# A two-layer graph kernel: zero stores placed anew, an early scatter, and one-hot rows of two units by one comparison

## The diff under test

The zero stores: four tiles instead of six go first on ScalarE's queue, then twelve, one (before: two) for each stage refill, on SyncE's, and nine are issued by ScalarE inside the first three tiles of the build, from a buffer of zeros read four times. The load of `x` waits until the first records' numbers are there. GpSimd scatters 128 rows of zeros into an unused table ahead of its first real scatter. VectorE makes `ohs` and `ohd` of two units by one `tensor_tensor` comparison with broadcast operands, and the weighted one by `scalar_tensor_tensor`, with a semaphore of its own.

```diff
-        ohd = sb("ohd", [P, 4, P])
-        ohs = sb("ohs", [P, 4, P])
+        ohp = sb("ohp", [P, 4, 2, P])
+        ohs, ohd = ohp[:, :, 0, :], ohp[:, :, 1, :]
...
-        iotaF = sb("iotaF", [P, P])
-        iotaD = sb("iotaD", [P, P])
+        iotaP = sb("iotaP", [P, 2, P])
+        iotaF, iotaD = iotaP[:, 0, :], iotaP[:, 1, :]
...
-        ZFIRST, ZMID, MIDDLE = 6, 15, 8
+        ZFIRST, ZMID, ZLATE, MIDDLE = 4, 10, 16, 8
...
+        ZERO_AT = (5, 13, 21)
...
+        def zero_more(eng, t):
+
+            at = records[t * P * TC:(t + 1) * P * TC, :].rearrange("(p j) r -> p (j r)", p=P)
+            eng.dma_start(at.rearrange("p (a r) -> p a r", a=4),
+                          zeros[:, 0:TC * REC // 4].unsqueeze(1).broadcast_to([P, 4, TC * REC // 4])).then_inc(zeros_rest, 16)
...
-                    for t in range(zeroed, min(T, zeroed + 2)):
-                        zero_tile(sp, t, zeros_mid if t < ZMID else zeros_rest)
-                    zeroed = min(T, zeroed + 2)
+                    zero_tile(sp, zeroed, zeros_mid if zeroed < ZMID else zeros_late)
+                    zeroed += 1
...
+            pool.iota(slotI[:, 0, :], [[0, 1]], base=0, channel_multiplier=1).then_inc(warm_rows, 1)
+            pool.wait_ge(zeros_set, 1)
+            pool.wait_ge(warm_rows, 1)
+            pool.indirect_dma_start(
+                out=table[:, :], out_offset=bass.IndirectOffsetOnAxis(ap=slotI[:, 0, :], axis=0),
+                in_=zeros[:, 0:D], in_offset=None).then_inc(warm_done, 16)
+            pool.wait_ge(warm_done, 16)
+
             pool.wait_ge(zeros_first, 16 * ZFIRST)
...
             for t in range(ZFIRST):
                 zero_tile(act, t, zeros_first)
+            act.wait_ge(pads_set, 2)
+            act.wait_ge(first_meta, 1)
             act.dma_start(x_sb[:, 1:T, :], x[NR:N, :].rearrange("(t p) f -> p t f", p=P)).then_inc(x_in, 16)
-            act.wait_ge(pads_set, 2)
...
+                        if isinstance(q, int) and q == 0 and m < 3 and j in ZERO_AT:
+                            zero_more(act, ZLATE + m * len(ZERO_AT) + ZERO_AT.index(j))
...
-                    dve.wait_ge(built, q * (NREC * TC) + (u + 1))
-                    dve.tensor_scalar(ohd[:, s, :], iotaD[:, :], r[:, DE + 3:DE + 4], None, ALU.is_equal)
-                    ins = dve.tensor_scalar(ohs[:, s, :], iotaF[:, :], r[:, DE + 2:DE + 3], None, ALU.is_equal)
-                    if j in WEIGHED:
-                        ins = dve.tensor_scalar(ohw[:, s, :], iotaF[:, :], r[:, DE + 2:DE + 3], r[:, DE + 1:DE + 2],
-                                                ALU.is_equal, ALU.mult)
-                    ins.then_inc(ohd_ready, 1)
-
-                AHEAD = 3
+                    dve.wait_ge(built, q * (NREC * TC) + (u + 2))
+                    dve.tensor_tensor(ohp[:, s:s + 2, :, :], iotaP[:, :, :].unsqueeze(1).broadcast_to([P, 2, 2, P]),
+                                      rec[:, m, j:j + 2, DE + 2:DE + 4].unsqueeze(3).broadcast_to([P, 2, 2, P]),
+                                      ALU.is_equal).then_inc(ohd_ready, 2)
+                    for k in range(2):
+                        if j + k in WEIGHED:
+                            r = rec[:, m, j + k, :]
+                            dve.scalar_tensor_tensor(out=ohw[:, s + k, :], in0=iotaF[:, :], scalar=r[:, DE + 2:DE + 3],
+                                                     in1=r[:, DE + 1:DE + 2].broadcast_to([P, P]), op0=ALU.is_equal,
+                                                     op1=ALU.mult).then_inc(ohw_made, 1)
+
+                AHEAD = 2
```

More of the change, by code:

```diff
@@ L161, in build_graph_layers @@
         first_meta = sem("first_meta")
+        warm_rows = sem("warm_rows")
+        warm_done = sem("warm_done")
         pads_set = sem("pads_set")
@@ L176, in build_graph_layers @@
         zeros_mid = sem("zeros_mid")
+        zeros_late = sem("zeros_late")
         zeros_rest = sem("zeros_rest")
@@ L216, in build_graph_layers @@
         ohw_ready = sem("ohw_ready")
+        ohw_made = sem("ohw_made")
         built = sem("built")
@@ L264, in build_graph_layers @@
         STORES = 4
+        ZERO_AT = (5, 13, 21)
+        assert T == ZLATE + 3 * len(ZERO_AT)
         LOADS = ((0, 6), (6, TC))
@@ L336, in all_zeroed @@
             eng.wait_ge(zeros_mid, 16 * (ZMID - ZFIRST))
-            eng.wait_ge(zeros_rest, 16 * (T - ZMID))
+            eng.wait_ge(zeros_late, 16 * (ZLATE - ZMID))
         @block.sync
@@ L373, in _ @@
                     stage_meta(n + 1, k)
-                    for t in range(zeroed, min(T, zeroed + 2)):
-                        zero_tile(sp, t, zeros_mid if t < ZMID else zeros_rest)
-                    zeroed = min(T, zeroed + 2)
+                    zero_tile(sp, zeroed, zeros_mid if zeroed < ZMID else zeros_late)
+                    zeroed += 1
+            assert zeroed == ZLATE
             sp.wait_ge(pos_ready, 2)
@@ L545, in _ @@
                 scatter_units(FIRST, MIDDLE)
-                pool.wait_ge(zeros_rest, 16 * (T - ZMID))
+                pool.wait_ge(zeros_late, 16 * (ZLATE - ZMID))
+                pool.wait_ge(zeros_rest, 16 * (T - ZLATE))
                 scatter_units(MIDDLE, UNITS - 1)
@@ L891, in chunk @@
                     if j in WEIGHED:
-                        pe.wait_ge(ohd_ready, q * (NREC * TC) + (u + 1))
+                        pe.wait_ge(ohw_made, q * (NREC * len(WEIGHED)) + (m * len(WEIGHED) + WEIGHED.index(j) + 1))
                     else:
@@ L1229, in one_hots @@
                     m, j, s = (u // TC) % NREC, u % TC, u % 4
-                    r = rec[:, m, j, :]
                     if j in (LOADS[0][0], LOADS[1][0]):
@@ L1254, in tile @@
                             add_edges(t - 1, 1 - par, EDGE_ADDS.index(j))
-                        if not (isinstance(q, int) and q == T // NREC and j + AHEAD >= TC):
+                        if j % 2 == 0 and not (isinstance(q, int) and q == T // NREC and j + AHEAD >= TC):
                             one_hots(q, u + AHEAD)
@@ L1281, in add_last @@
                                       ALU.add).then_inc(last_added, 1)
-                for u in range(AHEAD):
-                    one_hots(0, u)
+                one_hots(0, 0)
                 build_tiles(dve, tile)
```

## The computation

```python
row, col = src, dst
h = relu(layernorm(x))
h0 = h @ W_lin + b_lin
msg = h0[col] + (edge_attr @ W_edge + b_edge)
x = x + relu(segment_sum(msg, row))
h = relu(layernorm(x))
# gcn_conv twice, with self loops of weight 1:
#   deg = segment_sum(w, row); norm = rsqrt(deg)[row] * w * rsqrt(deg)[col]
#   out = segment_sum(norm * (h @ W)[col], row) + b
x = x + gcn_conv(relu(gcn_conv(h, W1, b1)), W2, b2)
```

## Baseline

| | |
|---|---|
| profiled execution's own time, its span | 910.87 us, 908.9 us |
| busy: PE, DVE, ACT, POOL | 823.0, 529.5, 474.9, 426.6 us |
| the scatters (L520): first start, last start; shortest, median, longest | 25.8 us, 576.0 us; 867, 959, 4406 ns |
| what POOL waited for before a scatter | issue 119.9 us (393 times), DMA of edge attributes 20.9 us (once), DMA of `metaX` 8.6 us (21 times) |
| 160 to 200 us, busy: PE, DVE, ACT, POOL | 39.66, 37.13, 37.09, 30.85 us (31 scatters) |
| 300 to 400 us, busy: PE, DVE, ACT, POOL | 93.78, 83.68, 83.69, 76.58 us (77 scatters) |
| 400 to 500 us, busy: PE, DVE, ACT, POOL | 86.68, 72.02, 73.53, 76.38 us (78 scatters) |
| 640 us to the end, busy: PE, DVE, ACT, POOL | 262.85, 18.50, 27.48, 0.00 us |
| chain that ended last, by engine | PE 39%, POOL 24%, issue 15%, DMA 11%, DVE 8% |

### One profiled run, no edit

The page is one execution under the profiler, slowest core; times in us unless marked ns, Lnnn a source line. Parts: engine busy times, 40 slices in busy tenths (PEclk is TensorE's granted clock), DMA queues, the critical chain, the costliest instruction groups (busy, mean ns, idle before and its releaser), DMA issues.

```text
span 908.9 us, 19755 instructions
## 1 busy us (share of the span) xinstructions
PE 823.0 (91%) x5447; PEld 618.6 (68%) x5447; DVE 529.5 (58%) x2141; ACT 474.9 (52%) x1903; POOL 426.6 (47%) x431
## 2 busy tenths in 40 slices
PE   5676699999989999888898979998999999999997
PEld 3235488899878988778787868985555556555554
DVE  7988789999879978777777867855000004000002
ACT  1102799999979979777777867862010002000001
POOL 1777767777777777777777777300000000000000
PEclk9855699999989999998888988998999999999999
DMA  8699757476656676655556554465888886888872
GB/s 317 175 358 357 227 154 210 146 197 200 170 160 190 190 184 172 190 175 165 166 165 170 181 152 155 157 217 192 310 305 294 311 310 213 302 311 301 302 262 71
DMA packets 158781, 199.65 MB, mean 220 GB/s; under 512 B 118270, under 2 KB 125357, under 8 KB 152274
## 3 DMA queue, kind: packets, MB, share of 16 engines
q1 hardware_dynamic: 129032, 138.31, 48.2%
q10 hardware_dynamic: 16330, 45.80, 13.7%
q0 software_dynamic: 13312, 14.48, 5.3%
HBM read 118.83 MB, written 78.68 MB: 217 GB/s over the span
## 4 chain that ended last, share of the span: by engine, by line
PE 39%; POOL 24%; issue 15%; DMA 11%; DVE 8%; SPq 3%; POOLq 0%; ACT 0%; DVEq 0%; ACTq 0%
PE acc L986 29%; POOL records L520 24%; DMA records<-stage 6%; DMA stage<-metaX 5%; PE acc L915 1%; PE acc L876 1%; PE acc L792 1%; PE acc L858 1%; DVE arena L1124 1%; PE acc L793 1%; PE acc L920 1%; SPq L358 1%; DVE arena L1063 1%; DVE z_sb L1378 1%; DVE stats L1141 1%
## 5 line engine op out<-in xcount | busy, mean ns | idle before, releaser
L520 POOL DMA_INDIRECT records<-stage x416 | 422.3, 1015 | 149.7 <-issue 119.9
L915 PE MATMUL acc<-ohw,ohd 128*128 128x128 f32 (+1 forms) x1300 | 278.2, 297 | 0.0
L986 PE MATMUL acc<-arena,ohd 128*128 128x447 f32 (+1 forms) x700 | 265.4, 541 | 3.8 <-DVE x_sb L1357 3.8
L676 ACT ACTIVATE arena<-acc 128x256 f32<-128x256 f32 (+1 forms) x625 | 239.4, 383 | 54.2 <-PE acc L920 40.2
L1235 DVE TENSOR_SCALAR ohd<-iotaD,rec 128x128 f32<-128x128 f32 x650 | 203.0, 312 | 82.8 <-PE acc L920 45.0
L920 PE MATMUL acc<-rec,ohs 128*128 128x66 f32 x1300 | 229.6, 260 | 0.0
L986 PEld LDWEIGHTS acc<-arena,ohd 128*128 128x128 f32 x700 | 133.5, 191 | 134.6 <-issue 134.4
L915 PEld LDWEIGHTS acc<-ohw,ohd 128*128 128x128 f32 x1300 | 209.5, 201 | 0.0
L920 PEld LDWEIGHTS acc<-rec,ohs 128*128 128x128 f32 x1300 | 208.0, 202 | 0.3
L630 ACT ACTIVATE ohw<-ohs,rec 128x128 f32<-128x128 f32 x450 | 182.6, 406 | 27.3 <-DVE ohs L1236 27.1
L1236 DVE TENSOR_SCALAR ohs<-iotaF,rec 128x128 f32<-128x128 f32 x650 | 194.8, 300 | 0.3
(11 more groups left out here) (179 smaller groups left out, 448.3 us busy)
## 6 DMA issues: line engine op xcount, KB each, us to landing
arena<-wmat SPq DMA_DIRECT2D x50, 1562.5 KB, 7.1
wmat<-arena ACTq DMA_DIRECT2D x72, 390.5 KB
rec<-records SPq DMA_DIRECT2D x25, 680.0 KB, 4.8
records<-rec SPq DMA_DIRECT2D x19, 884.0 KB, 6.7
stage<-in_edge_attr_dram SPq DMA_DIRECT2D x103, 128.0 KB
wmat<-arena ACTq DMA_DIRECT2D x24, 391.0 KB
records<-stage POOLq DMA_INDIRECT x416
records<-rec ACTq DMA_DIRECT2D x6, 884.0 KB, 8.9
```

Source lines behind the costliest of these rows:

```text
L520: pool.indirect_dma_start(out=records[:, :], out_offset=bass.IndirectOffsetOnAxis(ap=stage[0:n, k, c, REC:ROW].bitcast(I32), axis=0), in_= ...
L676: act.activation(rows[:, par, :, at:at + n], work[j % 2][:, 0:2 * P].rearrange("p (m n) -> p m n", m=2)[:, :, 0:n], ACT.Copy)
L915: pe.matmul(b[:, P:P + n], ohd[:, s, :], ohw[:, s, P - n:P], start=True, stop=(j < TC - 1), skip_group_check=True)
L986: mm = pe.matmul(acc[:, to:to + n], hslot[:, k, :], wslot[:, k, at:at + n], start=first, stop=False, skip_group_check=True)
```

## On the chip

The edit cost 3.4% of the run time.

The changed kernel takes 941.98 us (median of 4 runs, 939.4 to 942.62) against 911.1 us before: a ratio of 1.0335, 95% interval 1.0305 to 1.0364. The profiled execution took 941.48 us, its span is 939.4 us, 30.5 us longer than before.

What follows compares the result with a forecast made beforehand. GpSimd's row of scatters was taken to bound the kernel from 25.8 to 577 us. 911 - 3.4 - 2 - 2 + 34 = 938 us, taken as 936 since some may overlap waits; range 899 to 953 us.

Steps and rivals of the forecast that it cites:

- 7.4 us of savings that were forecast: Whole kernel: 3.4 us from the first scatter, 2 us of waits for `metaX`, 2 us in the last tile.
- GpSimd's scatters bound the kernel before, from 25.8 us on.: GpSimd's row, 25.8 to 577 us: 422.3 us busy and 119.9 us of issue fill all but some 9 us.
- The early scatter saves 3.4 us.: Start of GpSimd's scatters: the early one takes on the first's 4.41 us against 0.96 later, saving 3.4 us.
- Fewer zero stores ahead save 2 us of waits for `metaX`.: GpSimd's waits for `metaX`, 8.6 us in all: fewer zero stores ahead may save 2 us.
- A pair's comparison takes 0.59 to 0.77 us.: VectorE's one-hots: one comparison of 512 elements takes 0.59 to 0.77 us, replacing 1.2 us for a pair.
- It adds 0.10 us to a scatter, 34 us in all.: Scatters beside VectorE's two-operand work: 0.10 us more each, for 350 scatters 34 us.
- The weighted one-hots by `scalar_tensor_tensor` add to it as well.: VectorE, each tile: 8 weighted comparisons of about 0.35 us count in the 11.6 us of added two-operand work.
- 2 us are gained behind the last scatter by a freer VectorE.: Last tile, with no scatters left: VectorE's shorter comparisons may give 2 us.
- The other side: if the comparisons do not hold the scatters up, 903 us, and up to 10 us less.: Build: without a hold on GpSimd, about 903 us, up to 10 less through TensorE; faster by over 1% had chance 0.26.

## Afterwards

### Why the prediction was right, and where its steps were not

The forecast was 936 us, between 899 and 953, as slower; the kernel took 942.0 us against 911.1, by 3.35%. The main cause is the one that it named: a scatter on GpSimd waits while VectorE runs the new comparison of 512 elements, with two operands in SBUF and 0.695 us long, and GpSimd's row of 416 scatters sets the time of the build. The 368 scatters that start behind the flag at 92 us (which tells that the edges are sorted) took 398.6 us instead of 370.7, 27.9 of the 30.5 us that the span grew. In the old kernel the pairs' comparisons alone made 940.0 us. Exchanging only them for four short one-operand ones in each pair, with all other parts of the change left in, brought the last scatter from 605.1 us back to 574.7 us (576.0 before); why that kernel was no faster stands below. That the total came within 6 us is in part luck: 7.4 us of savings that were forecast did not come, and the loss was sized 6 us too high.

What the rows show as the difference is the length of one instruction. Short one-operand comparisons hold a scatter too, until they end: in the kernel before, 33 of 36 scatters that started at least 0.09 us into one and met its end 0.13 us or more later ended 0.83 us behind it, as those under the long comparison do. But what was left of 0.28 us cost these 36 only 0.04 us each. No run had a long one-operand comparison, so whether the second operand matters beside the length is open.

Step by step:

- **GpSimd's scatters bound the kernel before, from 25.8 us on.** Right from the flag at 92 us on. With every second scatter left out the old kernel fell to 870.6 us, and the chain of its waits went over from GpSimd to TensorE. Ahead of the flag it was wrong: the chain that ended last runs there over VectorE's work for the flag (11.91 us of it from 62.49 us on), not over the scatters.
- **The early scatter saves 3.4 us.** Missed: it saved nothing. The first real scatter did shrink from 4.41 to 0.96 us, and scatter 33 started 3.6 us earlier. But the first 48 scatters are all that may run before the flag that VectorE works out, and that came no earlier (VectorE's last instruction for it starts at 89.79 us against 89.14); scatter 49 started at 92.12 us against 92.01. Nor are the 3.4 us a fixed price: with the comparison of 256 elements for one unit put into the old kernel, and no early scatter, the first scatter took 1.15 us and scatter 49 started at 92.27 us. GpSimd's timeline (start us, length us, what, and in brackets the idle time before) shows scatter 49 on both sides. Before, it comes to the flag without a wait:

```profile
92.01 0.96 POOL L520 DMA_INDIRECT records<-stage  x1 [0.30 <-issue]
```

After, it arrives early and stands idle for 3.5 us:

```profile
92.12 0.96 POOL L532 DMA_INDIRECT records<-stage  x1 [3.50 <-issue]
```

- **Fewer zero stores ahead save 2 us of waits for `metaX`.** Missed: the waits went from 8.6 to 9.2 us. With the zero stores, the load of `x` and the early scatter changed and the one-hots left as they were, the kernel took 916.4 us, 0.66% over the one before; in its trace two waits of 5.1 and 5.6 us fall where ScalarE stores zeros within the build, or just behind. In the changed kernel itself there is one such wait, of 3.7 us at 139.8 us, where the kernel before had one of 2.5 us at 115.7 us. That the stores make these waits is read from their place in time; no run left only them out.
- **A pair's comparison takes 0.59 to 0.77 us.** Right: 0.695.
- **It adds 0.10 us to a scatter, 34 us in all.** The mechanism held, the term was sized too high: 0.076 us and 27.9 us. The forecast took the 0.18 us seen under back-to-back two-operand work and scaled it by the share of time so covered, 54%. What happens is a wait for the end of one instruction: a scatter that starts under a comparison waits until it ends, 0.19 us in the mean, and two in five of the scatters between 200 and 600 us (114 of 288) are not held by one. So the length of the instruction counts more than the share. With comparisons of 424 ns for one unit each, nothing paired, and together longer than the 695 ns ones, a scatter took only 1.033 us and the kernel 919.7 us, where proportion to the share would give about as much as the pairs.
- **The weighted one-hots by `scalar_tensor_tensor` add to it as well.** Hardly, in this kernel: between 200 and 600 us 21 scatters met one in their first 0.13 us and took 0.97 us in the mean. It nearly always follows the long comparison, and a scatter held by that goes on at its end. Where it followed one-operand comparisons, scatters that started under it did wait, 0.21 us in the mean of 22, five of them through the next operation too. So its place, not its kind, seems to have made it harmless.
- **2 us are gained behind the last scatter by a freer VectorE.** Missed: from the start of the last scatter to the end it was 332.9 us before and 334.3 us after.
- **The other side: if the comparisons do not hold the scatters up, 903 us, and up to 10 us less.** Wrong as far as the runs tell, and this is what the forecast overlooked. Making one-hots by pairs lets VectorE start only once the second slot of a pair is free, with two units of lead instead of three. VectorE then waits for TensorE (153.2 us in all, where its first comparison of a unit waited 45.0 us before), and TensorE and ScalarE for VectorE. With the scatters' limit taken away in both kernels, by leaving out every second one, the old one ran in 870.6 us, the changed one in 918.0 us; from 400 to 500 us they did 927 and 846 matmuls, at the same granted clock of 0.98. So even with a scatter that costs what it did, the pairs had nothing to win here: the ring of TensorE, VectorE and ScalarE with them is slower by 47 us than the old one, and its time is above the 911 us of the kernel before. (The two runs differ by the whole change; in that stretch only the one-hots differ.) Pairs with one-operand comparisons, whose four instructions are longer together, came to 946.3 us with the scatters at their old pace.

The two losses do not add: the build goes at the slower of two paces. The scatters' pace moved from about 911 to 940 us, the ring's from 871 to 918, and the scatters' stayed the slower. This is also why a change that took 66 us of work off VectorE gave nothing: in the old build VectorE set neither pace, and in the new ring it counts by when it may start and by how long TensorE waits for a whole pair; these two were not measured apart.

That the pairs' ring, with a comparison as fast as this one but without the hold on the scatters, would end near 918 us is drawn from the run with half of the scatters; the comparison with one operand outside SBUF was not tried.

### What to carry to other kernels

When GpSimd issues indirect DMAs on the path that sets the end, count what is left of the VectorE instruction that a scatter starts under as a hold on it: many short instructions can be the better bargain although VectorE is busier (529.5 us busy at 911 us, 463.5 at 942 us). Find the pace of the second-slowest ring before merging work across units, since a merge takes lead away from it; leaving half of the limiting work out, in both versions, shows that pace in one run each. And before a saving at the start is counted, look for the next wait that all must pass, here a flag at 92 us; the chain that ended last showed that the path ran over it.

### What the runs showed of the hardware

- A scatter of 128 rows takes 0.96 us on GpSimd, of which 0.13 us lie ahead of the point where it waits for VectorE and 0.83 us behind it. The wait ends with VectorE's instruction, not in proportion to the overlap; the longest scatter of the changed kernel took 1.49 us.
- The two-operand comparison is hardly lengthened by scatters: with 512 elements it took 679 to 766 ns, 693 in the median. The one-operand comparison of 128 elements is: in the kernel before, between 200 and 560 us, it took 0.28 us in the median and over 0.40 us, up to 0.53, in 71 cases, all of which started 0.45 to 0.85 us into a scatter.
- One-operand comparisons of 128 elements (`tensor_scalar`, f32) hold a scatter too: 36 that started at least 0.09 us into one and met its end 0.13 us or more later took 0.996 us in the mean instead of 0.96, and 33 of them ended 0.83 us behind its end. With a lead under 0.09 us most scatters kept their 0.96 us. The Trainium skill's page "SBUF — State Buffer", section "Who interferes with whom", has it that a VectorE instruction with at most one SBUF input leaves GpSimd alone outside the modes that use two ports. These comparisons did not leave it alone; in which mode they ran no run here shows.
- The first indirect DMA took 4.41 us on GpSimd in the kernel before and 3.94 us with the pairs alone, but 1.15 us in two other runs without an early scatter (the old kernel with a comparison of 256 elements for each unit, and the old kernel with half of its scatters). In the second of these a scatter at 68.5 us took 7.42 us. So the 3.4 us come in some executions and not in others; the early scatter itself took 1.15 us, and whether it takes anything off the first real one is not shown.
